# Expert slots of a mixture of experts: weights copied into rings by addressed transfers instead of read in place

## The diff under test

The split weights of all experts are kept in two tensors in which one expert's parts lie together: 2 KB (up) and 1 KB (down) in each partition. For each slot SyncE loads the expert's number and issues two more transfers, from these tensors into rings of four places, 262 KB for the up products and 131 KB for the down products. TensorE waits for the transfer and reads the ring's place, known when the program is built; it loads no number. The weights of the first four slots are issued as soon as the tables (and, in the first layer, the split weights) are there; then the rows of the first four slots; from slot 4 on the rows and the weights of a slot are issued in turn by the same queue.

```diff
+        self.up_parts = nm.sb("up_parts", [P, NE, 2, 2, H], F16)
+        self.down_parts = nm.sb("down_parts", [P, NE, 2, NC, P], F16)
+        self.up_hi, self.up_lo = self.up_parts[:, :, 0], self.up_parts[:, :, 1]
+        self.down_hi, self.down_lo = self.down_parts[:, :, 0], self.down_parts[:, :, 1]
...
+    UR, DR = 4, 4
...
+            def fetch_weights(s):
+                e = sp.value_load(expert_tab[0:1, s:s + 1], min_val=0, max_val=E)
+                if s >= UR:
+                    sp.wait_ge(u_ready, s - UR + 1)
+                sp.dma_start(up_w[:, s % UR], ew.up_parts[:, bass.ds(e, 1)].rearrange("p a k w h -> p (a k) w h")).then_inc(up_w_in[s % UR], 16)
+                if s >= DR:
+                    sp.wait_ge(y_in_psum, s - DR + 1)
+                sp.dma_start(down_w[:, s % DR], ew.down_parts[:, bass.ds(e, 1)].rearrange("p a k c d -> p (a k) c d")).then_inc(down_w_in[s % DR], 16)
+
+            sp.wait_ge(tables_ready, 1)
+            if first_layer:
+                sp.wait_ge(up_split, NE)
+                sp.wait_ge(down_split, 2)
+            for s in range(UR):
+                fetch_weights(s)
             sp.wait_ge(scattered, (2 * NT + 2) * 16)
             if first_layer:
                 sp.wait_ge(spare_in, 16)
-            sp.wait_ge(tables_ready, 1)
-            for s in range(SLOTS):
+            for s in range(UR):
                 fetch_rows(s)
+            for s in range(UR, SLOTS):
+                fetch_rows(s)
+                fetch_weights(s)
...
             def expert_up(s):
-                e = experts[s]
+                pe.wait_ge(up_w_in[s % UR], 16 * (s // UR + 1))
                 pe.wait_ge(gT_ready, s + 1)
...
-                            lhs = wt[:, bass.ds(e, 1), which, c * P:(c + 1) * P].rearrange("p a b -> p (a b)")
-                            last = nc.tensor.matmul(ps[:, s % 2, c * SLOT:(c + 1) * SLOT], lhs, xgT[:, s % 2, part],
+                            last = nc.tensor.matmul(ps[:, s % 2, c * SLOT:(c + 1) * SLOT],
+                                                    up_w[:, s % UR, k, which, c * P:(c + 1) * P], xgT[:, s % 2, part],
...
-                    if which == 0 and s + 1 < SLOTS:
-                        expert_of(s + 1)
...
             def expert_down(s):
-                e = experts.pop(s)
+                pe.wait_ge(down_w_in[s % DR], 16 * (s // DR + 1))
                 pe.wait_ge(lo_ready, s + 1)
...
-                            rhs = wp[:, bass.ds(e, 1), c].rearrange("p a d -> p (a d)")
-                            last = nc.tensor.matmul(o_ps[:, s % 2, j * P:(j + 1) * P], hp[:, s % HR, cols], rhs,
+                            last = nc.tensor.matmul(o_ps[:, s % 2, j * P:(j + 1) * P], hp[:, s % HR, cols], down_w[:, s % DR, k, c],
```

More of the change, by code:

```diff
@@ L149, in sorted_moe @@
     NE = E + 1
-    H = ew.up_hi.shape[3]
+    H = ew.up_parts.shape[4]
     NC = H // P
@@ L233, in sorted_moe @@
         y_sb = nm.sb("y_sb", [P, YR, J, P], F32)
+        up_w = nm.sb("up_w", [P, UR, 2, 2, H], F16)
+        down_w = nm.sb("down_w", [P, DR, 2, NC, P], F16)
         if fetched_here:
@@ L276, in sorted_moe @@
         row_in = [nm.sem(f"row_in{i}") for i in range(XR)]
+        up_w_in = [nm.sem(f"up_w_in{i}") for i in range(UR)]
+        down_w_in = [nm.sem(f"down_w_in{i}") for i in range(DR)]
         gT_in_psum = nm.sem("gT_in_psum")
@@ L793, in transpose_rows @@
                 last.then_inc(gT_in_psum, 1)
-            experts = {}
-            def expert_of(s):
-                experts[s] = pe.value_load(expert_tab[0:1, s:s + 1], min_val=0, max_val=E)
             def expert_up(s):
-                e = experts[s]
+                pe.wait_ge(up_w_in[s % UR], 16 * (s // UR + 1))
                 pe.wait_ge(gT_ready, s + 1)
@@ L806, in expert_up @@
                     for c in range(NC):
-                        for i, (wt, part) in enumerate(((ew.up_hi, 0), (ew.up_hi, 1), (ew.up_lo, 0))):
-                            lhs = wt[:, bass.ds(e, 1), which, c * P:(c + 1) * P].rearrange("p a b -> p (a b)")
-                            last = nc.tensor.matmul(ps[:, s % 2, c * SLOT:(c + 1) * SLOT], lhs, xgT[:, s % 2, part],
+                        for i, (k, part) in enumerate(((0, 0), (0, 1), (1, 0))):
+                            last = nc.tensor.matmul(ps[:, s % 2, c * SLOT:(c + 1) * SLOT],
+                                                    up_w[:, s % UR, k, which, c * P:(c + 1) * P], xgT[:, s % 2, part],
                                                     start=(i == 0), stop=(i == 2))
                     last.then_inc(done, 1)
-                    if which == 0 and s + 1 < SLOTS:
-                        expert_of(s + 1)
             def expert_down(s):
-                e = experts.pop(s)
+                pe.wait_ge(down_w_in[s % DR], 16 * (s // DR + 1))
                 pe.wait_ge(lo_ready, s + 1)
@@ L823, in expert_down @@
                         cols = slice(c * SLOT + j * P, c * SLOT + (j + 1) * P)
-                        for hp, wp in ((h_hi, ew.down_hi), (h_hi, ew.down_lo), (h_lo, ew.down_hi)):
-                            rhs = wp[:, bass.ds(e, 1), c].rearrange("p a d -> p (a d)")
-                            last = nc.tensor.matmul(o_ps[:, s % 2, j * P:(j + 1) * P], hp[:, s % HR, cols], rhs,
+                        for hp, k in ((h_hi, 0), (h_hi, 1), (h_lo, 0)):
+                            last = nc.tensor.matmul(o_ps[:, s % 2, j * P:(j + 1) * P], hp[:, s % HR, cols], down_w[:, s % DR, k, c],
                                                     start=(n == 0), stop=(n == 3 * NC - 1))
@@ L859, in _ @@
                 pe.wait_ge(bias1_ready, 1)
-            expert_of(0)
             transpose_rows(0)
```

## The computation

```python
D, H, E, K, S = (128, 256, 8, 2, 1)
sg = jnp.einsum('td,sdh->tsh', xf, sw1)
su = jnp.einsum('td,sdh->tsh', xf, sw3)
shared_out = jnp.einsum('tsh,shd->td', jax.nn.silu(sg) * su, sw2)
logits = xf @ router_w.T + experts_bias
rw, sel = jax.lax.top_k(logits, K)
rw = jax.nn.softmax(rw.astype(jnp.float32), axis=-1).astype(x.dtype)
cw = (jax.nn.one_hot(sel, E, dtype=x.dtype) * rw[..., None]).sum(axis=1)
g = jnp.einsum('td,edh->teh', xf, w1)
u = jnp.einsum('td,edh->teh', xf, w3)
eo = jax.nn.silu(g) * u
moe_out = jnp.einsum('te,teh,ehd->td', cw, eo, w2)
return (moe_out + shared_out).reshape(b, l, d)
...
x = x + 0.5 * _L0_ffn_ref(_layernorm(x), ...)
x = x + _L0_attn_ref(_layernorm(x), ...)
x = x + 0.5 * _L0_ffn_ref(_layernorm(x), ...)
x = x + 0.5 * _L1_ffn_ref(x, ...)
x = x + _L1_attn_ref(_layernorm(x), ...)
x = x + 0.5 * _L1_ffn_ref(x, ...)
```

## The kernel as it stood

| | before |
|---|---|
| time, median of 3 (lowest to highest) | 1421.33 us (1420.17 to 1421.97) |
| time of the profiled execution | 1422.06 us |
| its span | 1420.3 us |
| TensorE matmul busy | 1114.0 us (78%) |
| VectorE busy | 981.8 us (69%) |
| ScalarE busy | 719.0 us (51%) |
| GpSimd busy | 875.5 us (62%) |
| hardware queue q1: packets, MB, share of 16 engines | 54288, 39.66, 10.7% |
| software queue q0: packets, MB, share of 16 engines | 9440, 21.02, 4.4% |

### Its profile

One profiled execution on the slowest core, in us unless ns is written; L12 is line 12 of the kernel. 1 busy time (PEld: TensorE's weight loads), 2 busy tenths in 40 slices (PEclk: granted clock), 3 DMA queues, 4 the chain that ended last, 5 costly groups with the idle time before them and its releaser, 6 DMA issues. The chain is left out here.

```text
span 1420.3 us, 32566 instructions
## 1 busy us (share of the span) xinstructions
PE 1114.0 (78%) x11651; PEld 833.5 (59%) x11698; DVE 981.8 (69%) x2522; ACT 719.0 (51%) x1308; POOL 875.5 (62%) x1044
## 2 busy tenths in 40 slices
PE   2745992589999999999999983855992686999788
PEld 1524771356666666666666652434772574777667
DVE  6864884477777777777777735764782874888773
ACT  4713551246666666666666754612551453434164
POOL 4774775236666666666666654774774432888852
PEclk9967996589999999999999995876997697999989
DMA  8414321000000000001000000114332200000001
GB/s 226 128 59 114 107 84 43 23 23 24 24 24 24 24 24 24 24 24 25 24 25 16 17 2 10 46 51 118 107 88 85 66 1 1 1 1 1 0 16 45
DMA packets 63883, 62.76 MB, mean 44 GB/s; under 512 B 10992, under 2 KB 53392, under 8 KB 63344
## 3 DMA queue, kind: packets, MB, share of 16 engines
q1 hardware_dynamic: 54288, 39.66, 10.7%
q0 software_dynamic: 9440, 21.02, 4.4%
HBM read 28.10 MB, written 24.17 MB: 37 GB/s over the span
## 5 line engine op out<-in xcount | busy, mean ns | idle before, releaser
L1590 DVE TENSOR_REDUCE diff_q_pack<-diff_s_ps 128x2 f16<-128x512 f32 (+1 forms) x384 | 261.2, 693 | 122.5 <-PE diff_s_ps L1718 120.9
L1471 ACT ACTIVATE diff_prob<-diff_st_ps 128x512 f32<-128x512 f32 x384 | 227.3, 602 | 179.5 <-PE diff_st_ps L1735 178.8
L1422 POOL TENSOR_SCALAR_AFFINE_SELECT diff_prob<-diff_prob 128x256 f32<-128x256 f32 (+1 forms) x384 | 186.3, 492 | 180.2 <-ACT diff_prob L1471 176.9
L371 POOL DMA_INDIRECT exp_ys<-moe_y_sb,moe_dest x156 | 151.4, 970 | 78.9 <-ACT moe_y_sb L465 47.8
L354 POOL DMA_INDIRECT exp_xs<-moe_xh,moe_rows x128 | 131.4, 1027 | 47.6 <-issue 37.9
L1718 PE MATMUL diff_s_ps<-diff_k_one,diff_qT 128*128 128x128 f16 (+1 forms) x1024 | 150.1, 250 | 4.3 <-DVE diff_q_pack L1590 2.5
L1735 PE MATMUL diff_st_ps<-diff_qmT,diff_k_one 128*128 128x256 f16 (+1 forms) x1024 | 147.4, 247 | 1.3 <-ACT diff_prob L1471 1.2
L1758 PE MATMUL diff_ot_ps<-diff_prob,diff_v 128*32 128x128 f32 x3072 | 124.2, 279 | 14.3 <-DVE diff_oT L1642 9.7
L1398 POOL TENSOR_TENSOR diff_rms<-diff_ms,all_neghalf 128x8 f32<-128x8 f32 x64 | 104.9, 1640 | 5.5 <-DVE diff_ms L1614 5.5
L1718 PEld LDWEIGHTS diff_s_ps<-diff_k_one,diff_qT 128*128 128x128 f16 x1024 | 91.1, 99 | 20.4 <-issue 1.1
L1758 PEld LDWEIGHTS diff_ot_ps<-diff_prob,diff_v 128*32 128x32 f32 x3072 | 72.8, 109 | 49.2 <-issue 27.7
(11 more groups left out here) (307 smaller groups left out, 3085.4 us busy)
## 6 DMA issues: line engine op xcount, KB each, us to landing
moe_xg<-exp_xs SPq DMA_DIRECT2D x78, 130.0 KB, 2.2
diff_k_one<-diff_kT SPq DMA_DIRECT2D x128, 64.0 KB, 2.0
ffn_yg<-exp_ys SPq DMA_DIRECT2D x8, 512.0 KB, 3.9
diff_yg<-exp_ys SPq DMA_DIRECT2D x14, 256.0 KB, 2.9
exp_ys<-moe_y_sb,moe_dest POOLq DMA_INDIRECT x156
all_x<-in_x SPq DMA_DIRECT2D x4, 512.0 KB, 6.1
moe_up<-in_w SPq DMA_DIRECT2D x16, 128.0 KB, 3.3
exp_xs<-moe_xh,moe_rows POOLq DMA_INDIRECT x128, 2.3
```

The lines of the kernel that those rows point to most:

```text
L371: nc.gpsimd.indirect_dma_start(out=ew.ys, out_offset=bass.IndirectOffsetOnAxis(ap=dest[:, s, j:j + 1], axis=0), in_=y_sb[:, s % YR, j], in ...
L1422: nc.gpsimd.affine_select(out=pr, in_=pr, compare_op=ALU.is_ge, fill=0.0, base=0, pattern=[[0, n], [1, P]], channel_multiplier=-1).then_in ...
L1471: nc.scalar.activation(prob[:, u % RING], st_ps[:, u % 2], ACT.Exp, scale=SCALE).then_inc(exp_ready, 1)
L1590: nc.vector.tensor_reduce(q_pack[:, par, j, m0:m0 + n, 3 * HD], s_ps[:, u % 2].rearrange("p (m k) -> p m k", m=n), op=ALU.max, axis=AX.X, ...
```

## Expected

Rows queued behind the wait for an old down product were to bound two steps at 3.9 plus 2.2 us, 3.05 us per step; 0.55 us more over 78 slots adds 43 us, giving 1464 us, 8 in 10 between 1430 and 1530 us.

## Timing with the edit

Slower: a run takes 4.3% more time than it did.

The changed kernel takes 1481.65 us (median of 8 runs, 1479.45 to 1487.87) against 1420.89 us for the kernel before (8 runs, 1418.32 to 1422.69). The ratio is 1.0434, with a 95% interval from 1.0416 to 1.0453: it is slower by about 61 us. The profiled execution took 1485.38 us, its span is 1483.7 us.

What follows compares the result with a forecast made beforehand.

Steps and rivals of the forecast that it cites:

- the period of a slot: In each slot stage: at least 3.05 us per step, 0.55 us more than before, times 78 slots, 43 us.
- GpSimd's two stores per slot set the pace before: Slot stage before the change: two stores of 0.96 us, each after about 0.3 us, give 2.5 us per slot.
- TensorE's gap of 0.33 us for the load of the expert's number: Before u_ps on TensorE: the change removes this gap, worth nearly nothing with GpSimd at 2.5 us.
- a chain of 3.9 us: From a down product's end to the rows' landing: issue 0.37, number load 0.3, landing 2.2, down weights 0.5, traffic 0.5 us.
- the load of the rows' number: Chain term on the rows' way: loading the row number takes about 0.3 us, estimated from TensorE's gap.
- the 0.5 us for other traffic: Chain term on the rows' way: other transfers delay the rows by perhaps 0.5 us.
- the transfers would fill 2.4 of every 2.5 us: DMA in slot stages: full use about 274 GB/s; weights need 1.4 us beside the present 1.0 us.
- the first weights cost nothing: Start of the slot stages: the first weights come while the scatters still run and should cost nothing.

## Afterwards

### Why the prediction was right in direction and too low in size

The forecast was 1464 us, from 1430 to 1530, and slower; measured was 1481.65 us against 1420.89 us. Direction and range held. One term of the sum was mis-sized: the period of a slot, forecast at 3.05 us, is 3.33 us. The mechanism behind that term was not the one that set the pace, so the closeness of the forecast is in part luck.

**The main cause.** One queue, SyncE's, must do for each slot three issues of transfers and two loads of a number into a register where it did one of each, and the slot cannot go faster than that round. In the trace of the changed kernel the rows issue takes 0.39 us, the gap to the up issue with the load of the expert's number 0.70 us, the up issue 0.50 us, a gap 0.14 us, the down issue 0.51 us, and the gap with the load of the next rows' number 1.10 us: 3.34 us, where the kernel before needed 2.5 us per slot. Just below it lies a second limit, the order of the queue: rows issued behind the wait for an old down product. With the rows issued eight slots ahead alone the kernel took 1477.31 us, with the expert's number loaded once per stage alone 1473.11 us, with both 1438.88 us. The two limits together stand for some 43 of the 61 us. With both edits and half of the weights' bytes it took 1431.62 us, against 1419.18 us for the kernel before measured beside it; these last 12 us stay open.

**That GpSimd's two stores per slot set the pace before, so that TensorE's gap of 0.33 us for the load of the expert's number was worth nothing.** This held. The kernel before, with that load taken out of TensorE's loop, took 1427.38 us, no less than before (ratio 1.0065, 1.0048 to 1.0081): TensorE ran at 2.19 us per slot until the ring of outputs was full, and then at GpSimd's 2.5 us. Why it was some us slower is open.

**That the rows, issued behind the wait for an old down product, form a chain of 3.9 us, that two slots take this plus TensorE's own 2.2 us, and that this sets the pace at 3.05 us per slot.** The chain is real and well sized as a whole, but it did not set the pace. In the changed kernel a down product ended at 186.42 us, SyncE issued the down weights at 186.54 and the rows at 187.95, and TensorE began on these rows at 190.21: 3.8 us. These are lines of TensorE's timeline in the changed kernel; a transpose carries the wait for its rows in brackets:

```profile
186.20 0.22 PE L840 MATMUL moe_o_ps<-moe_down_w,moe_h_lo 128*128 128x128 f16 x1
186.80 0.40 PE L814 MATMUL moe_t_ps<-exp_ident_h,moe_xg 128*128 128x128 f16 x4 [0.38 <-DMA moe_xg<-exp_xs]
...
190.21 0.40 PE L814 MATMUL moe_t_ps<-exp_ident_h,moe_xg 128*128 128x128 f16 x4 [1.03 <-DMA moe_xg<-exp_xs]
```

With the load of the expert's number taken from SyncE's loop this chain took over and the slots took 3.18 us. But in the kernel as changed it was not the longest limit: with the rows issued eight slots ahead, so that it was gone, the kernel still took 1477.31 us, 4 us less. Its 3.8 us also came out right by terms that missed one another: the load of the rows' number was put at 0.3 us, and 0.93 us passed here between the down issue and the rows issue, while the 0.5 us for other traffic don't show in the rows' landing (2.3 us, against 2.2 us before).

**What the sum left out.** SyncE's work was counted only where it lay in that chain, and never added up for one slot as it was for GpSimd and TensorE. That round of 3.34 us against 3.05 us is 0.29 us for each of 78 slots, 23 us; the forecast was 18 us short, so this is about the size of the miss. Adding up alone would not have found it: at the prediction's own prices, 0.37 us for an issue and 0.3 us for a number load (taken from TensorE's gap), three issues and two loads are 1.7 us and look harmless. SyncE's own price stood in the trace of the kernel before, where the first rows issues of the second stage follow each other without a wait. This is SyncE's timeline from 972 to 976 us, four issues drawn together:

```profile
972.22 3.80 SPq L326 DMA_DIRECT2D moe_xg<-exp_xs  x4
```

Four issues of 0.37 us in 3.80 us leave 0.77 us for each of the three gaps with a load. At this price the round comes to 2.65 us, above GpSimd's 2.5 us, but still below 3.05 us. What was left showed only in the changed kernel: a weight issue takes 0.50 us, and the gap with the load behind a down issue 1.10 us.

**That the transfers would fill 2.4 of every 2.5 us.** Too high: at 194 GB/s the share was 0.61, which by the same ratio is 318 GB/s at full use, not 274, and 2.0 us of work per slot. Moving half of the weights' bytes took the time from 1481.65 to 1476.58 us only, in a single run. When a transfer of this size lands depends little on its bytes. The Trainium skill, page "SBUF — State Buffer", section "The DMA setup-cost knee", puts the fixed part of every transfer at roughly 2 us whatever the size. The trace of the changed kernel agrees: from issue to landing (medians) it has 2.0 us for 64 KB and for the 128 KB of a slot's down weights, 2.3 us for the 130 KB of its rows, and 3.0 and 4.0 us where results of 256 and 512 KB are read back (KB of 1024 bytes).

**That the first weights cost nothing.** This held: the first rows were issued at 118.2 us, against 118.7 us before. In the second stage they came 743.6 us after the start of the first stage's last store, against 742.5 us before.

### What to carry to other kernels

Add up the queue that issues transfers as if it were an engine: issues plus number loads plus gaps, per round of the loop, set beside the busiest engine's round. Take each price from that queue's own lines, not from another engine's gap. It isn't counted as busy, but the starts of its issues in the timeline give the round. And where a wait stands in a queue, all later transfers wait as well; put what is needed soonest ahead of it, and expect that removing one of two nearly equal limits shows almost nothing. Whether another engine's queue could have issued the weights at less cost was not tried.

### What the runs showed of the hardware

Loading a number from SBUF into a register cost TensorE a gap of about 0.33 us. The same kind of load cost SyncE about 0.65 us behind a rows issue (the gap fell from 0.70 to 0.05 us when the load was removed), and more behind a weight issue. This is how the first weights are issued in the changed kernel, and then with the expert's number loaded once per stage:

```profile
98.04 0.51 SPq L340 DMA_DIRECT2D moe_down_w<-exp_down_parts  x1
99.56 0.49 SPq L337 DMA_DIRECT2D moe_up_w<-exp_up_parts  x1
```

```profile
97.91 0.51 SPq L340 DMA_DIRECT2D moe_down_w<-exp_down_parts  x1
98.46 0.61 SPq L337 DMA_DIRECT2D moe_up_w<-exp_up_parts  x1
```

From the end of the down issue to the next up issue 1.01 us pass with the load and 0.04 us without it; the two other gaps of this kind there are 1.42 and 0.96 us with the load. So one and the same load took longer behind a down transfer of 131 KB than behind the rows. Ahead of a rows issue SyncE's gap was 1.10 us behind a down transfer of 131 KB and 0.85 us behind one of half that size. That the traffic just issued is what slows the load fits this, but no run showed it alone.

An issue took 0.39 us for the rows and 0.50 us for either weight transfer, and the same 0.50 us for half of the bytes. A down issue that followed the up issue within 0.05 us took 0.59 us in the median, whole or half, and up to 1.6 us.
